# Token pooling, its norm and the first layer norm moved into the MLP's tile loop of an audio tower

**Trace summary.** One profiled execution on the slowest core, in us unless ns is written; L12 is line 12 of the kernel. 1 busy time (PEld: TensorE's weight loads), 2 busy tenths in 40 slices (PEclk: granted clock), 3 DMA queues, 4 the chain that ended last, 5 costly groups with the idle time before them and its releaser, 6 DMA issues. The chain is left out here.

```text
span 2170.7 us, 51421 instructions
## 1 busy us (share of the span) xinstructions
PE 1969.1 (91%) x19507; PEld 1379.8 (64%) x19507; DVE 1239.8 (57%) x2035; ACT 1011.4 (47%) x2473; POOL 737.7 (34%) x1389
## 2 busy tenths in 40 slices
PE   3999999999999969999793999999989999999993
PEld 1777777777777747887671555555556666666662
DVE  4566656665656635555245344444346787777885
ACT  1566565565555634333222444444434454544541
POOL 1343434343434310000370233433311334444346
PEclk9999999999999989999765899999999999999995
DMA  2000000000000001000000000000000000000000
GB/s 81 20 11 11 10 10 19 10 10 10 10 10 0 1 5 36 0 0 0 1 1 0 2 2 0 0 0 0 2 2 2 2 5 5 7 5 7 7 5 15
DMA packets 17335, 17.68 MB, mean 8 GB/s; under 512 B 11568, under 2 KB 13776, under 8 KB 17168
## 3 DMA queue, kind: packets, MB, share of 16 engines
q1 hardware_dynamic: 17168, 15.43, 2.5%
HBM read 13.32 MB, written 2.10 MB: 7 GB/s over the span
## 5 line engine op out<-in xcount | busy, mean ns | idle before, releaser
L462 PE MATMUL pc<-cv_h,cv_ws 128*128 128x512 f32 x2112 | 557.7, 410 | 10.3 <-POOL cv_h L338 10.2
L462 PEld LDWEIGHTS pc<-cv_h,cv_ws 128*128 128x128 f32 x2112 | 387.2, 192 | 110.1 <-POOL cv_h L335 9.4
L2047 DVE TENSOR_REDUCE mx_mx<-mx_pS 128x8 f32<-128x1024 f32 x128 | 156.8, 1225 | 105.4 <-PE mx_pS L1751 76.0
L639 DVE SCALAR_TENSOR_TENSOR cv_h<-pa,cv_h 128x512 fp32r<-128x512 f32 x256 | 164.6, 683 | 40.3 <-ACT cv_h L527 40.3
L321 POOL CAST cv_h<-cv_h 128x508 fp32r<-128x508 f32 x64 | 38.9, 607 | 416.9 <-DVE cv_h L639 416.9
L806 PE MATMUL ml_p<-ml_z1s,ml_w2s 128*128 128x512 f32 x768 | 179.9, 394 | 0.0
L806 PEld LDWEIGHTS ml_p<-ml_z1s,ml_w2s 128*128 128x128 f32 x768 | 144.3, 189 | 29.6
L527 ACT ACTIVATE cv_h<-pa 128x512 fp32r<-128x512 f32 x256 | 137.8, 588 | 49.7 <-PE pa L416 32.5
L541 ACT ACTIVATE tok<-pt 128x128 f32<-128x128 f32 x448 | 117.7, 280 | 80.5 <-PE pt L428 80.5
L1751 PE MATMUL mx_pS<-mx_kT,mx_qT 32*128 32x128 f32 x2048 | 151.3, 286 | 0.0
L1760 PE MATMUL mx_pS<-mx_qA,mx_kT 32*128 32x128 f32 x2048 | 150.3, 285 | 0.0
(11 more groups left out here) (278 smaller groups left out, 4180.0 us busy)
## 6 DMA issues: line engine op xcount, KB each, us to landing
cv_xw<-x SPq DMA_DIRECT2D x16, 512.0 KB, 3.6
out<-tok SPq DMA_DIRECT2D x16, 128.0 KB, 2.0
weights<-mlp_w SPq DMA_DIRECT2D x1, 1024.0 KB, 7.4
feat<-w SPq DMA_DIRECT2D x1, 512.0 KB, 5.9
feat<-w SPq DMA_DIRECT2D x2, 256.0 KB, 6.3
weights<-masks SPq DMA_DIRECT2D x1, 512.0 KB, 3.7
weights<-ffq SPq DMA_DIRECT2D x1, 320.0 KB, 3.8
weights<-mlp_w SPq DMA_DIRECT2D x1, 256.0 KB, 4.8
```

The lines of the kernel that those rows point to most:

```text
L462: m = pe.matmul(pc[:, b, :], ws[:, a, first_tap[kind] + k, :], src[k][:, c], start=(at == 0), stop=(at == total - 1))
L639: dve.scalar_tensor_tensor(phases0(buf, LO, q), windows0(q), 0.0, phases0(buf, HI, q).bitcast(F32), ALU.max, ALU.subtract).then_inc(s_a0fr ...
L2047: dve.tensor_reduce(mx[:, :, :].rearrange("p e (n c) -> p n e c", c=HP)[:, ns, :, DH], pS[:, ns, :].rearrange("p n (e t) -> p n e t", e=NE ...
```

**Timings so far.**

| what | value |
|---|---|
| median of 3 runs | 2175.04 us (2174.55 to 2175.65) |
| the profiled execution | 2172.45 us, span 2170.7 us |
| TensorE busy over the span | 1969.1 us (91%) |
| VectorE, ScalarE, GpSimd busy | 1239.8, 1011.4, 737.7 us |
| 60 us of the MLP (850 to 910): TensorE, VectorE, ScalarE, GpSimd busy | 59.35, 31.72, 22.12, 0.00 us, clock 1.00 |
| 68 us of the pooling (1072 to 1140): the same | 60.32, 28.51, 16.20, 54.78 us, clock 0.64 |
| 30 us of the layer norm (1140 to 1170): the same | 3.15, 22.05, 6.49, 0.29 us, clock 0.58 |

**Reference program.**

```python
z = jax.nn.gelu(f @ mlp_w1 + mlp_b1, approximate=False)
z = jax.nn.gelu(z @ mlp_w2 + mlp_b2, approximate=False)
imp = jax.nn.sigmoid((z @ mlp_w3 + mlp_b3)[..., 0]) + TEMP
imp = imp / jnp.sum(imp, axis=1, keepdims=True) * (T / FACTOR)
Tn = T // FACTOR
cs = jnp.cumsum(imp, axis=1)
p = jnp.maximum(cs[:, :, None] - jnp.arange(Tn, dtype=cs.dtype)[None, None, :], 0.0)
pc = jnp.pad(p, ((0, 0), (0, 0), (0, 1)))
d = pc[:, :, :-1] - pc[:, :, 1:]
wmat = d - jnp.pad(d, ((0, 0), (1, 0), (0, 0)))[:, :-1, :]
pooled = jnp.einsum('btn,btc->bnc', wmat, f)
out = jnp.transpose(pooled, (0, 2, 1))
return jax.nn.relu(_cnorm(out, n4_w, n4_b))
...
h = h + _L0_attn_ref(_layernorm(h, axis=-1), L0_attn_Q, L0_attn_K, L0_attn_VO)
```

**Modification.** The stages of pooling and of the first layer norm go. Their work is done for each MLP tile of four blocks, in the same rounds, three to eight rounds behind the tile's first layer. The tokens lie on the partitions (two blocks of 64 tokens on 128 partitions), so that the channel norm's mean and variance are sums along the free axis; two transposes bring the tokens back. The sigmoid is 1/(1 + e^(-x)), with the power on GpSimd, and both norms take the power -1/2 on GpSimd in place of a square root and a reciprocal. The normed tokens are written over the features, which attention then reads. All rounds of the MLP are written out instead of looped, and the constants for the pooling are loaded behind a semaphore of their own. In the diff the removed functions are left out, as they stand above.

```diff
-            mlp_phase(nc, sem, d, wts, feat, imp)
-            pool_phase(nc, sem, wts, feat, imp, tok)
-        with ExitStack() as ph:
-            xn = ph.enter_context(nc.sbuf_tensor("xn", [P, B, TN + 1], F32))
-            norm_phase(nc, sem, "n1", tok, xn)
-            mix_phase(nc, sem, wts, xn, tok, out)
+            mlp_phase(nc, sem, d, wts, feat, tok)
+            mix_phase(nc, sem, wts, feat, tok, out)
...
+    NT = B // BT
+    NP = BT // 2
+    LAG = 8
+    xn = feat
...
+        pB = ph.enter_context(nc.psum_tensor("ml_pB", [P, BANK], F32))
+        pX = ph.enter_context(nc.psum_tensor("ml_pX", [P, BANK], F32))
+        logits, sums = pB[:, 0:BT], pB[:, BT:4 * BT].rearrange("p (a b) -> p a b", b=BT)
+        pooled = pX[:, 0:NP * C].rearrange("p (q c) -> p q c", c=C)
...
+            def first_layer(c):
+                for m in range(KT):
+                    ge(pe, s_g1, c * KT + (m - 1))
+                    if m == 0:
+                        pe.wait_ge(s_fs, c + 1)
+                    for i, (a, b) in enumerate(PASSES):
+                        m1 = pe.matmul(p1[:, m % 2, :], w1s[:, a, m * P:(m + 1) * P], fs[c % 2][:, b, :], start=(i == 0), stop=(i == 2))
+                    m1.then_inc(s_m1, 1)
+            def second_layer(h, m):
+                if m == 0:
+                    pe.wait_ge(s_zs, (h + 1) * KT)
+                ge(pe, s_g2, (h - 1) * KT + (m + 1))
+                for i, (a, b) in enumerate(PASSES):
+                    for k in range(KT):
+                        m2 = pe.matmul(p2[:, m, :], w2s[:, a, k, m * P:(m + 1) * P], z1s[h % 2][:, b, k, :],
+                                       start=(i == 0 and k == 0), stop=(i == 2 and k == KT - 1))
+                m2.then_inc(s_m2, 1)
+            def third_layer(g):
+                pe.wait_ge(s_acc, (g + 1) * KT)
+                ge(pe, s_cs, (g - 1) * 2)
+                for q in range(BT):
+                    m3 = pe.matmul(logits[:, q:q + 1], acc[g % 2][:, q * T:(q + 1) * T], ones[:, 0:1], start=True, stop=True)
+                m3.then_inc(s_m3, 1)
+            def back(g):
+                pe.wait_ge(s_yn, (g + 1) * NP)
+                pe.wait_ge(s_cen, min(g + 2, NT) * 3)
+                for p in range(NP):
+                    m = pe.transpose(pX[:, p * P:(p + 1) * P], yn[:, p, :], ident)
+                m.then_inc(s_back, 1)
+            def turn(g):
+                if g == 0:
+                    wts.wait_pooling(pe)
+                ge(pe, s_cen, g * 3)
+                ge(pe, s_relu, g - 1)
+                for q in range(BT):
+                    m = pe.transpose(pX[:, q * P:(q + 1) * P], feat[:, g * BT + q, :], ident)
+                m.then_inc(s_t, 1)
+            def summed(g):
+                if g == 0:
+                    wts.wait_pooling(pe)
+                pe.wait_ge(s_imp, (g + 1) * 3)
+                pe.wait_ge(s_neg, min(g + 2, NT))
+                for a, w in enumerate((upto, before, ones)):
+                    m = pe.matmul(sums[:, a, :], w[:, 0:P], imp[g % 2][:, :], start=True, stop=True)
+                m.then_inc(s_sum, 1)
+            def products(g):
+                pe.wait_ge(s_fT, g + 1)
+                pe.wait_ge(s_wm, g + 1)
+                for p in range(NP):
+                    for h in range(2):
+                        q = 2 * p + h
+                        m = pe.matmul(pooled[h * TN:(h + 1) * TN, p, :], wm[g % 2][:, q, :], fT[:, q * C:(q + 1) * C], start=True, stop=True)
+                m.then_inc(s_pool, 1)
+            for c in range(NT + LAG):
+                if group(c, 0) is not None:
+                    first_layer(c)
+                if group(c, 6) is not None:
+                    back(c - 6)
+                if group(c, 2) is not None:
+                    third_layer(c - 2)
+                if group(c, 1) is not None:
+                    second_layer(c - 1, 0)
+                if group(c, 4) is not None:
+                    turn(c - 4)
+                if group(c, 1) is not None:
+                    second_layer(c - 1, 1)
+                if group(c, 3) is not None:
+                    summed(c - 3)
+                if group(c, 1) is not None:
+                    second_layer(c - 1, 2)
+                if group(c, 4) is not None:
+                    products(c - 4)
+                if group(c, 1) is not None:
+                    second_layer(c - 1, 3)
...
+            def square(g):
+                act.wait_ge(s_cen, (g + 1) * 3)
+                ge(act, s_var, g)
+                act.activation(sq[:, :, :], cen[g % 2][:, :, :], ACT.Square).then_inc(s_sq, 1)
+            def scaled(g):
+                act.wait_ge(s_std, g + 1)
+                ge(act, s_back, g)
+                for p in range(NP):
+                    act.activation(yn[:, p, :], cen[g % 2][:, p, :], ACT.Copy, scale=vs[g % 2][:, p:p + 1]).then_inc(s_yn, 1)
+            def relu(g):
+                if g == 0:
+                    wts.wait_pooling(act)
+                act.wait_ge(s_back, g + 1)
+                act.activation(tokens(tok, g).rearrange("p b n -> p (b n)"), pX[:, 0:NP * P], ACT.Relu, bias=gb[:, 1:2],
+                               scale=gb[:, 0:1]).then_inc(s_relu, 1)
+            def turned(g):
+                act.wait_ge(s_t, g + 1)
+                ge(act, s_pool, g)
+                act.activation(fT[:, :], pX[:, :], ACT.Copy).then_inc(s_fT, 1)
+            def token_square(g):
+                act.wait_ge(s_lc, (g + 1) * 2)
+                ge(act, s_lvar, g)
+                act.activation(lsq[:, :, :], tokens(xn, g), ACT.Square).then_inc(s_lsq, 1)
+            for c in range(NT + LAG):
+                if group(c, 5) is not None:
+                    square(c - 5)
+                if group(c, 0) is not None:
+                    for m in range(KT):
+                        first_gelu(c, m)
+                if group(c, 6) is not None:
+                    relu(c - 6)
+                if group(c, 1) is not None:
+                    second_gelu(c - 1, 0)
+                if group(c, 4) is not None:
+                    turned(c - 4)
+                if group(c, 1) is not None:
+                    second_gelu(c - 1, 1)
+                    second_gelu(c - 1, 2)
+                if group(c, 6) is not None:
+                    token_square(c - 6)
+                if group(c, 1) is not None:
+                    second_gelu(c - 1, 3)
+                if group(c, 5) is not None:
+                    scaled(c - 5)
...
+            def inverse(v, n, scale, eps, half, signal, count):
+                pool.tensor_scalar(v[:, :], v[:, :], scale, eps, ALU.mult, ALU.add).then_inc(half, 1)
+                pool.wait_ge(half, count + 1)
+                pool.tensor_tensor(v[:, :], v[:, :], mhalf[:, 0:1].broadcast_to((P, n)), ALU.pow).then_inc(signal, 1)
+            def weights(g):
+                if g == 0:
+                    wts.wait_pooling(pool)
+                pool.wait_ge(s_cs, (g + 1) * 2)
+                ge(pool, s_pool, g - 1)
+                ge(pool, s_wm, g)
+                for a in range(2):
+                    pool.tensor_tensor(share[a][:, :, :], cs[:, a, :].unsqueeze(2).broadcast_to((P, BT, TN)),
+                                       iota[:, 0:TN].unsqueeze(1).broadcast_to((P, BT, TN)), ALU.subtract).then_inc(s_x, 1)
+                    pool.wait_ge(s_x, 2 * g + a + 1)
+                    inner, outer = share[a][:, :, 0:TN - 1], share[a][:, :, TN - 1:TN]
+                    pool.tensor_scalar(inner, inner, 0.0, 1.0, ALU.max, ALU.min).then_inc(s_share, 1)
+                    pool.tensor_scalar(outer, outer, 0.0, None, ALU.max).then_inc(s_share, 1)
+                pool.wait_ge(s_share, 4 * (g + 1))
+                pool.tensor_tensor(wm[g % 2][:, :, :], share[0][:, :, :], share[1][:, :, :], ALU.subtract).then_inc(s_wm, 1)
+            for c in range(NT + LAG):
+                if group(c, 6) is not None:
+                    g = c - 6
+                    pool.wait_ge(s_var, g + 1)
+                    inverse(vs[g % 2], NP, 1.0 / (C - 1), EPS, s_hvar, s_std, g)
+                if group(c, 3) is not None:
+                    g = c - 3
+                    pool.wait_ge(s_neg, g + 1)
+                    ge(pool, s_imp, g * 3)
+                    pool.tensor_tensor(power[:, :], base[:, 0:1].broadcast_to((P, BT)), neg[:, :], ALU.pow).then_inc(s_power, 1)
+                if group(c, 4) is not None:
+                    weights(c - 4)
+                if group(c, 7) is not None:
+                    g = c - 7
+                    pool.wait_ge(s_lvar, g + 1)
+                    inverse(lvar, BT, 1.0 / D, EPS, s_lhvar, s_lstd, g)
...
+            def negated(g):
+                dve.wait_ge(s_m3, g + 1)
+                ge(dve, s_power, g)
+                dve.tensor_scalar(neg[:, :], logits, -1.0, b3[:, 0:1], ALU.mult, ALU.subtract).then_inc(s_neg, 1)
+            def importance(g):
+                dve.wait_ge(s_power, g + 1)
```

(192 more changed lines are left out.)

193 lines of the change are left out of this document (7 added, 186 removed).

**Forecast.** TensorE was taken to bound the MLP, with two stages behind it that nothing overlaps. 2175 - 109.6 + 49 (rounds) + 28 (drain) = 2142 us, set at 2139 us because TensorE's bounds were rather high; range 2118 to 2162.

**After the run.**

| | kernel before | changed kernel |
|---|---|---|
| median, first series | 2174.80 us (2172.36 to 2175.65) | 2142.11 us (2136.60 to 2145.55) |
| profiled execution, span | 2172.45 us, 2170.7 us | 2142.11 us, 2140.2 us |
| GpSimd busy | 737.7 us | 816.8 us |
| TensorE busy | 1969.1 us | 1945.5 us |
| last third layer to attention's start | 109.6 us | 32.7 us |

It is near the forecast 2139 us and inside its range.

A forecast was written before the change was run, and what follows sets the result against it.

The forecast's parts named there:

- 109.6 us removed: From the last third layer to attention's first copy: two stages that nothing overlaps pass 109.6 us, which the change removes.
- Rounds: 49 us forecast: MLP rounds, limited by TensorE: pooling and norm work adds 3.9 us for a tile; some 12.5 rounds carry it, 49 us.
- Six transposes: TensorE in each MLP round: six added transposes for a tile at 0.20 us each, a low-clock price, 1.2 us.
- Products and sums: TensorE in each MLP round: 14 narrow matmuls for a tile, estimated at 0.12 us each, 1.7 us.
- The delay of the first layer by two ScalarE steps: ScalarE between rounds: the norm's square and scaling precede the next first GELU, the first layer waits, an estimated 1.0 us.
- Drain: 28 us forecast: After the last tiles' MLP: sums, weights, products and two norms, with small steps and hand-overs, estimated at 28 us.
- One chain over all engines: The drain, priced as a chain: GpSimd's weights twice, about 4 us a tile, and a four-column power of 1.02 us.
- The other engines have room: MLP rounds: VectorE, ScalarE and GpSimd stay below the new round of about 19 us; lags leave each hand-over about a round.
- the route to slower that the forecast feared most: MLP rounds: in-order engine waits for another's chain, rounds grow 9 us, 16 lose 144 us, about 2238 us; slower 0.07.

**Why the prediction was right.**

The forecast was 2139 us (2118 to 2162); measured were 2142.11 us, and 2135.51 us in a later series. Two stages that nothing overlapped are gone from the end of the MLP, and their work went into rounds that TensorE limits and into a shorter drain, the stretch from the last tile's third layer to attention. The forecast took the old stretch away and added a price for the rounds and one for the drain. Its terms, one by one:

- **109.6 us removed** between the last third layer and attention. This holds; 32.7 us stand there now. That it is the overlap that pays is shown by running the same new instructions behind the MLP instead of inside it: that kernel took 2222.73 us, slower than before (2171.27 us in that series), with 162.3 us for pooling and norm where the old form took 109.6. The main cause of the gain is that pooling and norm run beside the MLP's matmuls, although they have become dearer in themselves. Writing the MLP's rounds out instead of looping them gave nothing: in that kernel a round of the MLP alone took 14.91 us, against 14.94 before.
- **Rounds: 49 us forecast, 35.8 us measured** (from the start of the MLP to the last third layer 253.4 us before, 289.2 after). This term was too high. A full round grew by 3.04 us, not 3.9. Six transposes took 0.57 us instead of 1.2, because their price was an average over a stage that ran at a granted clock of 0.64: there eight of them took 1.74 us at a clock of 0.50 and 0.91 us at 1.00, and in the rounds the clock is 1.00. Products and sums took 1.17 us instead of 1.7. The delay of the first layer by two ScalarE steps ahead of its GELUs was foreseen at 1.0 us and was 0.77 us; with the two steps moved elsewhere the round fell from 17.98 to 17.20 us. Not foreseen were 0.53 us that the second layer takes more when other matmuls stand between its four pieces (11.53 us, against 11.00 before and 10.98 with the pieces back to back).
- **Drain: 28 us forecast, 32.7 us measured.** This term was too low. One chain over all engines was added up, with GpSimd's weights in it twice, but the engines work in order: between two tiles' weights GpSimd takes an older tile's power, and VectorE waits 4.13 us for it before it comes to the running sum that the next weights need. So a round of the drain took 7.8 us, and the last tile's weights started 14.8 us after its third layer. With the layer norm taken out of the rounds the drain fell to 22.1 us, and its own stage cost 22.9 us, so having the norm in the rounds saves 12.4 us; the rounds stayed at 17.98 us, so it costs TensorE nothing.
- **The other engines have room.** This held. In nine rounds of 161.8 us VectorE was busy for 104.2 us, GpSimd for 78.2, ScalarE for 66.9, and TensorE waited for nobody but for ScalarE in the first layer. So the route to slower that the forecast feared most, rounds held by another engine's chain, didn't come up. The power on GpSimd in place of a sigmoid isn't what gave the room: with the sigmoid on ScalarE and two table loads of 1.28 us a round, rounds took 17.97 us and the kernel 2131.30 us.

The mechanism was right; that the sum came within 3 us is in part luck. With the measured terms the forecast's sum would have been 2175 - 109.6 + 35.8 + 32.7 = 2134 us. The traces say so too: the change saves 109.6 - 35.8 - 32.7 = 41.1 us between the start of the MLP and attention, while the medians fell by 32.7 and 35.0 us. In the later series the changed kernel's trace has nearly the same two terms, 288.9 and 32.6 us, so these hardly vary. The remaining 6 to 8 us lie in stages whose code wasn't changed, but for the buffer that attention reads: in the first pair of traces the MLP started at 810.2 us instead of 806.7, and the stretch from attention to the end took 1008.0 us instead of 1001.0. Both vary without a change of code: the same changed kernel in the later series had 807.9 and 998.0 us, and in its other variants the stretch took 993.5 to 1007.0 us. A pause of about 79 us ahead of attention, with TensorE idle, didn't shorten it (1007.0 us), but that is not the state of the kernel before, where TensorE was busy for 69.7 of the 109.6 us. Whether these microseconds are chance, or something that the change costs the stages around it, stays open.

**What to carry to other kernels.**

Work that stands alone behind a loop may become dearer and still pay once it is inside, if the engine that limits the loop gets little of it: here 162 us of work alone cost 36 us in the rounds and 33 us in the drain. Price such work at the clock of the loop that takes it in, and price the drain by rounds of in-order engines, not by one chain. Look at what stands between the last and the first instruction of a round on the engine that feeds the limiting one: two small steps there cost 0.8 us a round, and moved elsewhere nothing that TensorE's rows show.

**What the runs showed of the hardware.**

- Putting other small matmuls between four pieces of twelve matmuls made these 48 take 0.53 us more (11.53 instead of 11.00 us), at an unchanged granted clock of 1.00. With the four pieces back to back they took 10.98 us.
- A transpose of 128 by 128 float32 values took 0.09 us from start to start in the rounds (0.35 us for four, granted clock 1.00). In the old pooling stage, whose clock averaged 0.64, eight took 0.91 us while it was 1.00 and 1.74 us while it was 0.50.
- GELU, copy with a scale, square and ReLU followed each other on ScalarE with one table load of 1.28 us in all of the rounds. The Trainium skill, "ScalarE: Activation LUTs", section "Table sets: the hidden batching unit", says that cheap functions such as ReLU and copy are in every table set; the trace agrees as far as GELU's set goes, and there the square needed no load either.
- GpSimd's clamp of 252 columns took 1.26 us on average in the rounds and 1.06 us in the drain. In the rounds that cost nothing, as TensorE waited only for ScalarE there.
